# A depthwise convolution moved wholly onto TensorE, with row-shifted copies and four column tiles, in a four-block image network

### Which function is being tuned?

```python
def _L1_conv_ref(x, dw_w, dw_b, bn1_g, ..., pw_w, pw_b, bn2_g, ...):
    # DW_THRESH, PW_THRESH = 4.0, 0.001
    h = lax.conv_general_dilated(x, dw_w, window_strides=(1, 1), padding=((1, 1), (1, 1)),
                                 feature_group_count=C_IN, dimension_numbers=dn)     # depthwise 3x3
    h = h + dw_b[None, :, None, None]
    h = jax.nn.relu(_bn(h, bn1_g, bn1_b, bn1_m, bn1_v))
    h = _prune(h, DW_THRESH)
    h = lax.conv_general_dilated(h, pw_w, ...)                                       # pointwise 1x1
    h = h + pw_b[None, :, None, None]
    h = jax.nn.relu(_bn(h, bn2_g, bn2_b, bn2_m, bn2_v))
    return _prune(h, PW_THRESH)
...
x = x + _L0_conv_ref(_gn(x), ...)    # routed 1x1 convolution
x = x + _L1_conv_ref(_gn(x), ...)
x = x + _L2_conv_ref(_gn(x), L2_conv_rot, 10)    # whitening: covariance, ten Newton steps, rotation
x = x + _L3_conv_ref(_gn(x), ...)    # coordinate attention
```

### Which lines change?

All nine taps go to TensorE in full fp32. For each image SyncE issues twelve copies within SBUF: for each group g of 32 channels and each row shift k, `xc` of these channels from row k on goes to partitions 32k to 32k+31 of `stack`. A matmul then sums three row taps at once (K=96), for 32 output channels (M=32), with weights that VectorE spreads once from a host-arranged table; three column shifts are accumulated, and the four channel groups write the four 32-partition strips of one bank. ScalarE reads the conv banks itself (`hidden`); `xh`, `xl`, `acc` and VectorE's taps are gone. The diff, cut to its core:

```diff
-TAPS = [(kh, kw) for kh in range(3) for kw in range(3)]
-PE_TAPS = 5
...
+CG = 32
+KS = 3
+STACK = KS * CG
+ROWS_W = H * PW
+STACKS = 3
+STACK_DMAS = KS * (C // CG)
...
         bn_bias = sb("bn_bias", [128, 2])
-        dw_hi = sb("dw_hi", [128, 9], F32R)
-        dw_lo = sb("dw_lo", [128, 9])
-        diag_hi = sb("diag_hi", [128, PE_TAPS, 128], F32R)
-        diag_lo = sb("diag_lo", [128, PE_TAPS, 128], F32R)
+        dw_stack = sb("dw_stack", [STACK, (C // CG) * KS, CG])
         ident_eps = sb("ident_eps", [128, 128])
...
         xc = sb("xc", [128, 3, PH, PW])
-        xh = sb("xh", [128, 2, PH, PW], F32R)
-        xl = sb("xl", [128, 2, PH, PW], F32R)
-        acc = sb("acc", [128, 2, N])
+        stack = sb("stack", [STACK, STACKS, C // CG, ROWS_W])
         s1 = sb("s1", [128, B])
...
             sp.dma_start(lat[:, :], late).then_inc(late_loaded, 16)
+            for b in range(B):
+                sp.wait_ge(xc_ready, b + 1)
+                if b >= STACKS:
+                    sp.wait_ge(conv_done, b - STACKS + 1)
+                flat = xc[:, b % 3, :, :].rearrange("p h w -> p (h w)")
+                for g in range(C // CG):
+                    for k in range(KS):
+                        sp.dma_start(stack[k * CG:(k + 1) * CG, b % STACKS, g, :],
+                                     flat[g * CG:(g + 1) * CG, k * PW:k * PW + ROWS_W]).then_inc(stacked[b], 16)
             for b in STORES:
...
             nc.vector.tensor_copy(w_half[:, :], ps_half[:, 0:128]).then_inc(w_half_ready, 1)
+            taps = (C // CG) * KS
+            nc.vector.tensor_tensor(dw_stack[:, :, :],
+                                    vec[0:STACK, V_DW:V_DW + taps].unsqueeze(2).to_broadcast([STACK, taps, CG]),
+                                    vec[0:STACK, V_PICK:V_PICK + CG].unsqueeze(1).to_broadcast([STACK, taps, CG]),
+                                    ALU.mult).then_inc(dw_stack_ready, 1)
             nc.vector.tensor_scalar(ident_eps[:, :], ident, EPS, None, ALU.mult)
             newton_idents = step(nc.vector.tensor_scalar(ident_15[:, :], ident, 1.5, None, ALU.mult))
...
 
-            def first_tap(b):
-
-                dve.wait_ge(conv_done, b + 1)
-                dve.wait_ge(xc_ready, b + 1)
-                if b >= 2:
-                    dve.wait_ge(hid_ready, b - 1)
-                for h in range(2):
-                    t = mine[0]
-                    nc.vector.scalar_tensor_tensor(
-                        rows(half(acc[:, b % 2, :], h)), shifted(xc, b % 3, TAPS[t], h * HR, HR),
-                        vec[:, V_DW + t:V_DW + t + 1], rows(ps_conv[h][:, 0:HALF]), ALU.mult,
-                        ALU.add).then_inc(conv_read, 1)
-
-            def other_taps(b):
-                dve.wait_ge(conv_read, 2 * b + 2)
-                for t in mine[1:]:
-                    ins = nc.vector.scalar_tensor_tensor(
-                        rows(acc[:, b % 2, :]), shifted(xc, b % 3, TAPS[t], 0, H), vec[:, V_DW + t:V_DW + t + 1],
-                        rows(acc[:, b % 2, :]), ALU.mult, ALU.add)
-                    if t != mine[-1]:
-                        after(step(ins))
-                ins.then_inc(acc_ready, 1)
-
             def pw_weights(b):
...
             def pointwise(b):
                 pe.wait_ge(pw_b_ready, b + 1)
-                pe.wait_ge(hid_ready, b + 1)
+                pe.wait_ge(conv_read, 2 * b + 2)
                 if b == PW_MIXED:
                     pe.wait_ge(x1_ready, B)
                 if b == PW_CONV:
...
                     ins.then_inc(gram_done, 1)
 
             def depthwise(b):
-                pe.wait_ge(xh_ready, b + 1)
-                pe.wait_ge(xl_ready, b + 1)
+                pe.wait_ge(stacked[b], 16 * STACK_DMAS)
                 if b == 0:
-                    pe.wait_ge(diag_ready, 2 * PE_TAPS)
-                else:
-                    pe.wait_ge(conv_read, 2 * b)
-                terms = ((diag_hi, xh), (diag_hi, xl), (diag_lo, xh))
+                    pe.wait_ge(dw_stack_ready, 1)
                 for h in range(2):
-                    for t in range(PE_TAPS):
-                        for k, (w, part) in enumerate(terms):
-                            ins = nc.tensor.matmul(ps_conv[h][:, 0:HALF], w[:, t, :],
-                                                   shifted(part, b % 2, TAPS[t], h * HR, HR),
-                                                   start=(t == 0 and k == 0), stop=(t == PE_TAPS - 1 and k == 2))
+                    if b >= 1:
+                        pe.wait_ge(conv_read, 2 * (b - 1) + h + 1)
+                    for kw in range(KS):
+                        for g in range(C // CG):
+                            window = stack[:, b % STACKS, g, :].rearrange("p (h w) -> p h w", w=PW)
+                            ins = nc.tensor.matmul(ps_conv[h][g * CG:(g + 1) * CG, 0:HALF], dw_stack[:, g * KS + kw, :],
+                                                   window[:, h * HR:(h + 1) * HR, kw:kw + W],
+                                                   start=(kw == 0), stop=(kw == KS - 1))
                 ins.then_inc(conv_done, 1)
 
             for _ in range(2):
...
 
-            act.wait_ge(first_loaded, 16)
-            act.wait_ge(dw_split, 1)
-            for t in range(PE_TAPS):
-                nc.scalar.activation(diag_hi[:, t, :], ident, ACT.Copy,
-                                     scale=dw_hi[:, t:t + 1].bitcast(F32)).then_inc(diag_ready, 1)
-                nc.scalar.activation(diag_lo[:, t, :], ident, ACT.Copy, scale=dw_lo[:, t:t + 1]).then_inc(diag_ready, 1)
-
             def first_block(b):
...
 
-            def high_part(b):
-                act.wait_ge(xc_ready, b + 1)
-                if b >= 2:
-                    act.wait_ge(conv_done, b - 1)
-                else:
-                    act.wait_ge(pads_set, 6)
-                nc.scalar.activation(inner(xh, b % 2), inner(xc, b % 3), ACT.Copy).then_inc(xh_ready, 1)
-
             def hidden(b):
 
-                act.wait_ge(acc_ready, b + 1)
+                act.wait_ge(conv_done, b + 1)
                 act.wait_ge(s1_ready, b + 1)
                 if b >= 2:
                     act.wait_ge(pw_done, b - 1)
-                nc.scalar.activation(hid[:, b % 2, :], acc[:, b % 2, :], ACT.Relu, bias=bn_bias[:, 0:1],
-                                     scale=s1[:, b:b + 1]).then_inc(hid_ready, 1)
-                act.wait_ge(hid_ready, b + 1)
+                for h in range(2):
+                    nc.scalar.activation(half(hid[:, b % 2, :], h), ps_conv[h][:, 0:HALF], ACT.Relu,
+                                         bias=bn_bias[:, 0:1], scale=s1[:, b:b + 1]).then_inc(conv_read, 1)
+                act.wait_ge(conv_read, 2 * b + 2)
                 nc.scalar.activation(junk[:, :], hid[:, b % 2, :], ACT.Sign, bias=thresh[:, 0:1],
                                      accum_out=above1[:, b:b + 1]).then_inc(above1_ready, 1)
 
...
                     first_block(s)
-                high_part(s - AT_CENTRE)
                 if AT_PW <= s < AT_GRAM:
                     second(s - AT_PW)
                 if s >= AT_Y:
                     normalised(s - AT_Y)
-                if s >= AT_TAPS:
-                    hidden(s - AT_TAPS)
+                if s >= AT_HIDDEN:
+                    hidden(s - AT_HIDDEN)
                 if s >= AT_GRAM:
                     second(s - AT_PW)
 
             hidden(6)
             second(5)
+            hidden(7)
             second(6)
-            hidden(7)
             turned_pixels(2)
...
 
-            for pad in (xc[:, :, :, :], xh[:, :, :, :].bitcast(F32), xl[:, :, :, :].bitcast(F32)):
-                nc.gpsimd.memset(pad[:, :, 0:PH:PH - 1, :], 0.0).then_inc(pads_set, 1)
-                nc.gpsimd.memset(pad[:, :, 1:1 + H, 0:PW:PW - 1], 0.0).then_inc(pads_set, 1)
+            nc.gpsimd.memset(xc[:, :, 0:PH:PH - 1, :], 0.0).then_inc(pads_set, 1)
+            nc.gpsimd.memset(xc[:, :, 1:1 + H, 0:PW:PW - 1], 0.0).then_inc(pads_set, 1)
...
                 if b == 0:
-                    pool.wait_ge(pads_set, 6)
+                    pool.wait_ge(pads_set, 2)
                 if b >= 3:
-                    pool.wait_ge(acc_ready, b - 2)
+                    pool.wait_ge(stacked[b - 3], 16 * STACK_DMAS)
                 c = col_x1(b)
                 nc.gpsimd.tensor_scalar(inner(xc, b % 3), rows(X1[:, b, :]), grp_nm[:, c:c + 1], 1.0, ALU.add,
                                         ALU.mult).then_inc(xc_ready, 1)
-
-            def low_part(b):
-                pool.wait_ge(xh_ready, b + 1)
-                if b >= 2:
-                    pool.wait_ge(conv_done, b - 1)
-                nc.gpsimd.tensor_tensor(inner(xl, b % 2), inner(xc, b % 3), inner(xh, b % 2).bitcast(F32),
-                                        ALU.subtract).then_inc(xl_ready, 1)
 
             def second(b):
 
...
                     mean_of_normalised(s - AT_Y)
-                low_part(b)
                 if AT_PW <= s < AT_GRAM:
```

(42 more changed lines are left out.)

### What did one profiled run look like?

How to read it: one execution, slowest core, us unless ns; L and a number is a source line. 1 busy time by engine, 2 the same in 40 slices (tenths; PEclk the granted TensorE clock), 3 DMA queues, 4 the chain that set the end, 5 groups by cost and what they waited for, 6 DMA issues and landing times.

```text
span 168.5 us, 2374 instructions
## 1 busy us (share of the span) xinstructions
PE 130.9 (78%) x710; PEld 107.3 (64%) x710; DVE 131.5 (78%) x344; ACT 77.2 (46%) x173; POOL 102.1 (61%) x195
## 2 busy tenths in 40 slices
PE   0897696889893979799877798776967899987740
PEld 0665595779691959699654596664846776755420
DVE  3997904989696979865998664289999698888993
ACT  4702510364729382679469652521212395443411
POOL 2633967487999989889959386100000655585960
PEclk9999969999999999999999999999597899999975
DMA  5970000000000000000000000000000000000346
GB/s 136 318 280 0 0 2 4 0 0 0 2 0 0 4 0 0 0 6 0 0 0 0 0 4 2 0 0 0 0 0 6 2 0 0 0 0 4 140 158 262
DMA packets 2749, 5.60 MB, mean 33 GB/s; under 512 B 432, under 2 KB 432, under 8 KB 2736
## 3 DMA queue, kind: packets, MB, share of 16 engines
q1 hardware_dynamic: 2736, 5.45, 9.2%
HBM read 3.09 MB, written 2.36 MB: 32 GB/s over the span
## 4 chain that ended last, share of the span: by engine, by line
DVE 35%; POOL 26%; PE 25%; issue 8%; ACT 3%; DMA 2%; SPq 0%; POOLq 0%; DVEq 0%; ACTq 0%
DVE sums L652 6%; PE bank L911 6%; PE bank L1018 5%; DVE X L753 5%; POOL xl L1331 4%; POOL xc L1324 4%; DVE acc L544 4%; PE bank L822 3%; POOL grp_r L1308 3%; DVE sums L651 3%; POOL grp_sq L1302 2%; DMA fst<-first_in 2%; POOL grp_nm L1298 2%; DVE s_parts L501 2%; POOL X L1340 2%
## 5 line engine op out<-in xcount | busy, mean ns | idle before, releaser
L911 PE MATMUL bank<-xh,diag_hi 128*128 128x288 f32 x80 | 25.9, 323 | 0.8 <-DVE acc L536 0.6
L544 DVE SCALAR_TENSOR_TENSOR acc<-xc,vec,acc 128x576 f32<-128x576 f32 x24 | 25.1, 1044 | 0.6
L911 PE MATMUL bank<-xh,diag_lo 128*128 128x288 f32 x80 | 25.0, 313 | 0.0
L911 PE MATMUL bank<-xl,diag_hi 128*128 128x288 f32 x80 | 25.0, 312 | 0.0
L822 PE MATMUL bank<-X,fst 128*128 128x288 f32 (+4 forms) x76 | 20.7, 380 | 0.0
L911 PEld LDWEIGHTS bank<-xh,diag_hi 128*128 128x128 f32 x80 | 15.9, 198 | 1.4 <-issue 0.9
L911 PEld LDWEIGHTS bank<-xl,diag_hi 128*128 128x128 f32 x80 | 15.9, 198 | 0.0
L911 PEld LDWEIGHTS bank<-xh,diag_lo 128*128 128x128 f32 x80 | 15.8, 198 | 0.0
L822 PEld LDWEIGHTS bank<-X,fst 128*128 128x128 f32 x76 | 14.6, 221 | 1.5
L1125 ACT ACTIVATE X<-bank,bias 128x288 f32<-128x288 f32 x16 | 7.1, 495 | 17.4 <-PE bank L855 17.4
L1405 POOL TENSOR_SCALAR means<-sums 128x192 f32<-128x192 f32 x2 | 0.7, 356 | 21.6 <-DVE sums L652 21.5
(11 more groups left out here) (190 smaller groups left out, 342.0 us busy)
## 6 DMA issues: line engine op xcount, KB each, us to landing
X<-x_in SPq DMA_DIRECT2D x8, 288.0 KB, 5.4
out<-X SPq DMA_DIRECT2D x8, 288.0 KB, 2.1
lat<-late_in SPq DMA_DIRECT2D x1, 416.0 KB, 6.7
fst<-first_in SPq DMA_DIRECT2D x1, 256.0 KB, 3.2
vec<-vectors_in SPq DMA_DIRECT2D x1, 37.5 KB, 1.9
```

What stands on the lines that cost most here:

```text
L544: ins = nc.vector.scalar_tensor_tensor(rows(acc[:, b % 2, :]), shifted(xc, b % 3, TAPS[t], 0, H), vec[:, V_DW + t:V_DW + t + 1], rows(acc[ ...
L911: ins = nc.tensor.matmul(ps_conv[h][:, 0:HALF], w[:, t, :], shifted(part, b % 2, TAPS[t], h * HR, HR), start=(t == 0 and k == 0), stop=(t ...
```

### What were the times without the change?

| | |
|---|---|
| time, median of 2 | 172.15 us (170.65 to 173.64) |
| the profiled execution: its time, its span | 170.26 us, 168.5 us |
| busy: PE, VectorE (DVE), GpSimd (POOL), ScalarE (ACT) | 130.9, 131.5, 102.1, 77.2 us |
| mean granted clock of TensorE | 0.951 of full speed |
| depthwise matmuls (L911) run from, to | 21.6 us, about 82 us |
| of 21 to 76 us: PE, VectorE, GpSimd, ScalarE busy | 46.07, 41.07, 45.97, 27.45 us |
| DMA from 12 to 145 us | next to none |

### What was predicted before the run?

No engine was taken as full; each slot becomes one closed loop through TensorE and ScalarE, 11.1 us instead of 8. 172 + 19 (middle) + 3 (copies) - 8 (tail) = 186 us, range 164 to 222.

### Faster or slower?

The edit cost 15.0% of the run time.

| | before | after |
|---|---|---|
| time, median | 170.49 us (10 runs) | 196.2 us (11 runs) |
| ratio after to before | | 1.150, 95% interval 1.1435 to 1.1561 |
| span of the profiled execution | 168.5 us | 194.9 us |
| mean granted clock of TensorE | 0.951 | 0.861 |
| first conv starts, last conv starts | 21.6, 78.0 us | 27.1, 104.1 us |

The changed kernel is 15% slower. The two starts place the 26.4 us between the spans: 5.6 ahead of the first conv, 20.6 in the seven steps from the first conv to the last (56.4 us before, 77.0 after, so 11.0 us instead of 8.05 a slot), -2.2 from the last conv to the last image, 2.4 behind it.

A forecast was written before the change was run, and what follows sets the result against it.

The forecast's parts named there:

- +19 us in the middle: Image pipeline: each slot becomes one closed loop of 11.1 us instead of 8, over six slots +19 us.
- +3 ahead of the first conv: Start of the pipeline: the twelve copies per image delay the first conv by some 3 us.
- -8 in the tail: End, where the last two images wait for their taps: minus 8 us in the sum, some 6 us given earlier.
- the length of a conv: TensorE: 48 passes of 0.24 us with only neighbouring column tiles overlapping, about 5.8 us per conv.
- the strongest way to the other side: TensorE: four tiles at once, conv 2.9 us, loop about 8.2 us, end at 165 us; faster by over 2%: 0.30.
- The loop through ScalarE: Each slot: conv, routed, statistics, pointwise, ScalarE's second stage and sign, half a bank, waits: 11.1 us instead of 8.
- a chain of 8.2 us: Slot loop if four column tiles run at once and a conv takes 2.9 us; the middle then stays.
- The copies: SyncE's queue: twelve issues of about 0.45 us and 1.9 us landing, 7 us per image, otherwise fitting in a slot.

### Why was the prediction right, and which of its steps were not?

**The time was right.** Forecast were 186 us, 164 to 222, and slower at 0.63; measured were 196.2 us against 170.5, a ratio of 1.150. The direction and the range held; the point was 10 us low. The forecast added +19 us in the middle, +3 ahead of the first conv and -8 in the tail (its own text had given the tail some 6). Measured were +20.6 over the seven steps between eight convs (the forecast counted six), +5.6 and -2.2, and +2.4 behind the last image, for which it had no term. The middle came out nearly right by luck, as the next steps show.

**The main cause.** All nine taps on TensorE cost little arithmetic: a conv of 24 fp32 matmuls in four column tiles takes 3.12 us, less than the 4.4 us of the five-tap one before. The kernel is slower because TensorE now waits for two closed chains, for ScalarE to empty the conv banks (17.2 us in all, up to 4.7 us at a time) and for the row-shifted copies (10.7 us), and is granted half its clock (0.52 in the third conv) after those gaps, so that six of eight convs take 4.8 to 6.0 us. Four runs of the changed kernel show it. With dummy matmuls in the gaps and all other work kept, every conv took 3.12 us and the kernel 178.7 us. With ScalarE emptying the banks first in its slot it took 179.3 us, and the waits for ScalarE fell from 17.2 us to 1.6. With both it took 180.4 us: what is left then is the chain through twelve copies, 8.7 us a slot. With ScalarE emptying the banks first and four copies per image instead of twelve it took 160.2 us, 5.6% under the kernel before. That last run leaves out the row shifts, which the convolution needs, so it shows the cause and is no kernel to use.

**The step that failed: the length of a conv.** The prediction put it at 5.8 us, on the guess that the two passes of a matmul keep its tile to itself, so that only neighbouring tiles overlap. At the full clock the trace of the changed kernel has 48 passes in 3.12 us, 0.065 us each, against 0.24 us for a full-width pass of the same 288 columns: 3.7 tiles at once. The Trainium skill, page "TensorEngine Tiling (Array Packing)", section "Key Properties", says that different tiles can execute weight loads and matmuls in parallel; the trace agrees, with those 3.7 of 4. That was the case the prediction had priced at 165 us as the strongest way to the other side (172 + 3 - 8 would have been 167). It happened, and the time did not come with it, since the conv's average in the kernel was 4.9 us for another reason (39.2 us over eight), the clock, which the prediction left out. Even with dummy matmuls that kept the clock the kernel took 178.7 us and not 165, by the copies and the tail below. In the slot two errors nearly cancelled: the conv was 0.9 us shorter than the 5.8 forecast, and all the rest of the slot 0.8 us longer (6.1 instead of 5.3).

**The loop through ScalarE was right in kind, and its links were partly others.** Forecast was one closed chain of conv, routed, statistics, pointwise, second stage and half of `hidden`, 11.1 us a slot instead of 8; measured were 11.0 instead of 8.05. In the later slots it runs instead through GpSimd's factors (the group statistics that scale and shift an image), which took from 77.55 to 80.44 us, and ScalarE's normalising behind them. And a chain of 8.2 us was forecast for convs of 2.9 us; with dummy matmuls keeping the clock the slot was 8.7 us with convs of 3.12. Since it was 8.7 as well when ScalarE's order was mended besides, that length cannot be put down to this loop alone.

**The copies were too cheap.** The prediction had twelve issues of 0.45 us and 1.9 us to land, 7 us per image, which delay the first conv by 3 us and otherwise fit in. The chain of waits of the changed kernel shows, for the last of the twelve copies of the first image:

```profile
24.37 0.59 SPq L376
25.00 2.09 DMA stack<-xc
27.13 5.29 PE bank L883 x48
```

An issue of such a copy holds SyncE for 0.59 us (the loads' 3.96 us over eight gave 0.50), 0.63 us from start to start, and from centring to conv it is 9.1 us; the first conv starts 5.6 us later. The Trainium skill, page "DMA: Bandwidth & Descriptors", section "Anatomy of one DMA — SWDGE (gpsimd) path", gives a fixed cost of about 2.0 us for a transfer that GpSimd issues. The copies here are issued by SyncE, and their 2.1 us from issue to landing are close to that. What is paid twelve times here is the issue, in one queue. That the copies fit in a slot held only as long as ScalarE's loop made the slot 11 us: in the changed kernel they ended the waits of the first three convs and had landed 2.6 to 6.9 us ahead of the other five; once ScalarE's order was mended, six of the eight convs waited for them, 17.7 us in all.

**The tail gave back a quarter of what was forecast.** Forecast was -8 us for the taps that vanish behind the last images; measured were 18.0 us from the last conv's start to the last image before and 15.8 after, -2.2. Two batches of matmuls that both kernels run only to keep TensorE's clock lie on the chain of waits there now, between the last pointwise convolutions, 1.94 and 1.56 us long:

```profile
112.78 1.94 PE bank L795 x8
114.84 1.56 PE bank L795 x6
```

No run left them out, so that they cost that much is argued and not shown, and why the rest of the 8 us did not come stays open.

**What stays open.** The gains overlap: 17 us for ScalarE's order alone, 17 for the clock alone, 3.5 for fewer copies alone, which is about 38 in sum and not 26. How the 26 us split is a matter of the order in which they are taken away. That both chains have to be shortened is what the run with both shortened shows (160.2 us). No run had fewer copies and a kept clock with ScalarE's old order, so how long its loop is by itself at the full clock is not known.

### What carries over to other kernels?

A stage that becomes cheaper on an engine can make it slower: look at what ends the engine's waits after the change, and at the granted clock in the conv's own window, before its arithmetic is blamed. When the emptying of a bank moves to another engine, place it where that queue releases the producer first, since an in-order queue ties the next matmul to everything ahead of it. Price stacked or shifted copies per issue in their queue, and look for the second chain, since here mending one of the two gave 17 us or 3.5 us and both gave 36.

### What did the runs show of the hardware?

- Four column tiles (K=96, M=32, 288 columns, full fp32) run 3.7 at once although each matmul makes two passes: 3.12 us for 24 matmuls, where a full-width pass of 288 columns takes 0.24 us.
- Without VectorE's taps, GpSimd's instructions became shorter with nothing changed in them. Centring (576 elements a partition) had a median of 1204 ns before, from 744 to 1324, and 750 ns after:

```profile
L1280 POOL TENSOR_SCALAR xc<-X,grp_nm x8: 744/750/752, 17.3 to 90.4; 128x576 f32<-128x576 f32 x8
```

  The addition behind the second stage went from 1675 to 1407 ns. In the kernel before, the two centrings ahead of VectorE's first tap (at 30.4 us) took 0.75 us each, and the six that ran beside taps 1.20 to 1.32 us. So part of what GpSimd cost before came with VectorE's taps beside it.
- Copies within SBUF at 80 GB/s beside a conv did not slow it: 3.12 us with them at 36 us and 3.12 without at 104 us.
